# Feed-forward stage: GpSimd's addition of b2 to a group put one step later, behind the power of the following group

**Profile.** How to read it: one execution, slowest core, us unless ns; L and a number is a source line. 1 busy time by engine, 2 the same in 40 slices (tenths; PEclk the granted TensorE clock), 3 DMA queues, 4 the chain that set the end, 5 groups by cost and what they waited for, 6 DMA issues and landing times. The chain is left out here.

```text
span 1029.0 us, 23777 instructions
## 1 busy us (share of the span) xinstructions
PE 894.9 (87%) x6119; PEld 803.8 (78%) x6119; DVE 629.3 (61%) x2044; ACT 610.1 (59%) x1292; POOL 668.9 (65%) x598
## 2 busy tenths in 40 slices
PE   5898999999999997978978898875499999999991
PEld 2797888888888985867866777664399999999991
DVE  3677888888888874665546666665144444444450
ACT  2565666766676645665577777762255555555550
POOL 4755665675656625444416777777378888888875
PEclk9699999999999998999998766665699999999996
DMA  7455556565565505000022222222255555555543
GB/s 200 129 130 135 152 142 165 148 155 140 152 159 145 146 8 197 2 0 1 2 67 84 83 82 85 84 65 83 64 69 71 71 72 68 71 70 71 70 61 28
DMA packets 125485, 95.89 MB, mean 93 GB/s; under 512 B 31778, under 2 KB 117795, under 8 KB 125283
## 3 DMA queue, kind: packets, MB, share of 16 engines
q1 hardware_dynamic: 100354, 76.78, 27.9%
q0 software_dynamic: 24960, 18.11, 13.2%
q10 hardware_dynamic: 128, 0.53, 0.3%
HBM read 56.95 MB, written 40.69 MB: 95 GB/s over the span
## 5 line engine op out<-in xcount | busy, mean ns | idle before, releaser
L1870 POOL DMA_INDIRECT out<-d_y,d_numbers x144 | 227.7, 1581 | 60.6 <-issue 38.3
L733 PEld LDWEIGHTS a_psO<-a_vx,a_probsT 128*128 128x128 f32 x1280 | 158.6, 196 | 31.7 <-POOL a_vx L387 15.6
L733 PE MATMUL a_psO<-a_vx,a_probsT 128*128 128x72 f32 x1280 | 165.7, 278 | 17.1 <-POOL a_vx L387 16.3
L374 POOL TENSOR_TENSOR a_kbd<-a_kfour,par 128x1232 fp32r<-128x1232 f32 x64 | 143.2, 2269 | 52.8 <-DMA a_kfour<-k_parts 52.8
L1936 ACT ACTIVATE d_hT<-d_psU,d_w 128x256 f32<-128x256 f32 x288 | 130.4, 473 | 66.7 <-PE d_psU L1976 62.4
L1985 PEld LDWEIGHTS d_psY<-d_w,d_hT 128*128 128x128 f32 x1152 | 150.9, 192 | 7.3
L1344 POOL DMA_INDIRECT rows<-c_drow,c_slot x128 | 123.9, 968 | 42.6 <-issue 38.1
L1985 PE MATMUL d_psY<-d_w,d_hT 128*128 128x128 f32 x1152 | 151.5, 275 | 0.0
L1976 PE MATMUL d_psU<-d_xT,d_w 128*128 128x256 f32 x576 | 149.8, 383 | 0.9 <-ACT d_xT L1930 0.9
L472 DVE TENSOR_REDUCE a_most<-a_psS 128x8 f32<-128x616 f32 x128 | 101.2, 791 | 35.8 <-PE a_psS L708 35.5
L611 ACT ACTIVATE a_probs<-a_shifted 128x616 f32<-128x616 f32 x128 | 91.4, 714 | 50.8 <-DVE a_shifted L476 50.5
(11 more groups left out here) (213 smaller groups left out, 1541.7 us busy)
## 6 DMA issues: line engine op xcount, KB each, us to landing
a_qfour<-q_parts SPq DMA_DIRECT2D x128, 128.0 KB, 2.9
a_kfour<-k_parts SPq DMA_DIRECT2D x64, 154.0 KB, 3.1
d_xt<-rows SPq DMA_DIRECT2D x72, 130.0 KB, 2.3
W<-weights SPq DMA_DIRECT2D x8, 578.0 KB, 6.9
X<-x_in SPq DMA_DIRECT2D x16, 256.0 KB, 2.9
q_parts<-a_qh SPq DMA_DIRECT2D x16, 256.0 KB, 3.2
q_parts<-a_ql SPq DMA_DIRECT2D x16, 256.0 KB, 2.2
out<-X SPq DMA_DIRECT2D x16, 256.0 KB
```

The source lines that it names most:

```text
L374: nc.gpsimd.tensor_tensor(kbd[p][:, b].rearrange("p j (h k) -> p j h k", k=KEYS), k4[:, :, b * KEYS:(b + 1) * KEYS].unsqueeze(2).to_broadc ...
L733: last = mm(psO[:, half * 128:half * 128 + VALUES], probsT[u % 2][:, c * 128:(c + 1) * 128], vx[p][:, c, 2 * b + half, 0:VALUES], start=c ...
L1870: nc.gpsimd.indirect_dma_start(out, bass.IndirectOffsetOnAxis(ap=numbers[k][:, j:j + 1].bitcast(U32), axis=0), y[k][:, j, :], None, comput ...
```

**Old kernel.**

- median of three runs: 1027.9 us (1024.88 to 1032.1)
- profiled execution: its time, its span: 1030.83 us, 1029.0 us
- PE (TensorE) busy over the span: 894.9 us, 87%
- POOL (GpSimd) busy: 668.9 us, 65%
- DVE (VectorE) busy: 629.3 us, 61%
- ACT (ScalarE) busy: 610.1 us, 59%
- mean granted clock of TensorE: 0.909 of full speed

**Reference program.**

```python
def _layernorm(x, axis=-1, eps=1e-05):
    m = jnp.mean(x, axis=axis, keepdims=True)
    v = jnp.var(x, axis=axis, keepdims=True)
    return (x - m) / jnp.sqrt(v + eps)

def _L0_ffn_ref(x, W1, b1, W2, b2):          # W1 (512, 128), W2 (128, 512)
    h = jnp.einsum('bsd,fd->bsf', x, _ternary(W1)) + b1
    h = jax.nn.gelu(h, approximate=False)
    return jnp.einsum('bsf,df->bsd', h, _ternary(W2)) + b2

x = x + _L0_xattn_ref(_layernorm(x), ctx_1024, ctx_1024, ...)
x = x + _L0_ffn_ref(_layernorm(x), L0_ffn_W1, L0_ffn_b1, L0_ffn_W2, L0_ffn_b2)   # here
x = x + _L1_xattn_ref(_layernorm(x), ctx_1024, ...)
x = x + _L1_ffn_ref(_layernorm(x), ...)
```

**Change tried.** GpSimd's `norm` is cut in two: the power stays in `norm`, and the addition of b2, with its wait for the four `xn` of the group, becomes `add_b2`. In step g GpSimd did `next_norm(g - 2)`, then the power of g+4, then b2 of g+4. Now it does the power of g+4, then `next_norm(g - 2)`, then b2 of g+3. Ahead of the loop b2 of a group likewise comes after the power of the following one. The other engines' programs are as they were.

```diff
@@ def norm(g, p):
                     if later(g, 2):
                         pool.wait_ge(xn_done, GB * (g - 1))
                     nc.gpsimd.tensor_tensor(rstd[p][:], veps[:], halves[:, 0:GB], ALU.pow).then_inc(rstd_done, 1)
+
+                def add_b2(g):
                     pool.wait_ge(xn_done, GB * g + GB)
                     nc.gpsimd.tensor_tensor(xg(g), xg(g), P("b2").unsqueeze(1).to_broadcast([128, GB, D]),
                                             ALU.add).then_inc(b2_added, 1)
@@
                 def step(g, p):
+                    if has(g, 4):
+                        norm(g + 4, p)
                     if type(g) is not int or g >= 2:
                         next_norm(g - 2, p)
-                    if has(g, 4):
-                        norm(g + 4, p)
+                    if has(g, 3):
+                        add_b2(g + 3)
 
                 for g in range(4):
                     norm(g, g % 2)
+                    if g:
+                        add_b2(g - 1)
                 over_groups(pool, step)
```

**Effect.** Run time went down by 1.4%.

The changed kernel takes 1013.7 us (median of four runs, 1012.8 to 1016.1) against 1029.3 us for four runs of the kernel before (the forecast started from 1027.9 us, the median of three): a ratio of 0.986, with a 95% interval from 0.9825 to 0.9895. The prediction was 1014.5 us.

What follows compares the result with a forecast made beforehand. A closed chain through GpSimd was taken to bound the feed-forward loop, and TensorE once it opened. Saving 7.5 x (7.95 - 6.1) = 14 us, nearly whole at the end, from 1027.9 us, it forecast 1014.5 us, range 1007 to 1022 us.

Steps and rivals of the forecast that it cites:

- The chain: Feed-forward loop: GpSimd's b2 addition and two powers, then VectorE's offset and ScalarE's xn, form one round trip of 7.89 us.
- The sum: Feed-forward loop, 430 to 490 us: 7.5 groups x (7.95 - 6.1) = 14 us saved.
- two of its terms: Feed-forward loop: 7.5 groups in the 60 us, and a group falling from 7.95 to 6.1 us.
- The 6.1 us that were allowed for a lap: Feed-forward loop: a group after the change, from TensorE's 5.9 us with an allowance because ScalarE's 5.2 us comes close.
- the two ends of the stage hardly move: Feed-forward stage before 410 us and at its end, where no norm is left: hardly any change in time.
- GpSimd was still ahead from 410 to 430 us: Early feed-forward stage: GpSimd ahead, TensorE busy 19.94 of 20 us with 149 matmuls, hence 5.9 us a group.
- the statistics which the power needs are there about a step earlier: Feed-forward loop after the change: the power for group g+4 finds its statistics ready about a step earlier.
- lost behind the stage: Stage after feed-forward: it starts when TensorE has finished, so the gain should reach the end nearly whole.
- The clock: Feed-forward stretches that were read: clock at 0.98 or 1.00, so nothing to win or lose there.

**Why the prediction was right.**

The main cause is one wait, together with what stood behind it. In the kernel before, GpSimd waited for a group's last xn before it added b2, and behind that wait stood the addition, the power for the norm of the next stage, and the power for the next group. ScalarE can only begin the next xn once that power is there, so GpSimd, VectorE and ScalarE took turns in a closed loop of 7.89 us a lap (from one addition of b2 to the next, one lap a group), while TensorE idled in each lap. When only this wait was taken away, with every operation of GpSimd left in its old place and order (b2 added into a copy of x), the kernel took 1014.1 us against 1025.1 us for the kernel before, and its feed-forward stage 112.2 us, as in the changed kernel with 112.0 us; before it was 126.7 us.

*The chain was named rightly.* The prediction read it from a lap of the timeline: b2, the next stage's power and this norm's power on GpSimd, then the offset, then xn, with 2.12 us of idle time on ScalarE and 1.37 us on TensorE. GpSimd held that lap from the start of its addition at 455.61 us to the offset at 459.62 us, 4.0 of 7.9 us. An extra power of 1.0 us on GpSimd in each lap shows the link directly: it made the kernel before 16.8 us slower, of which 13.5 us lie between the first and the last of the 16 additions, and the changed one no slower (1010.5 us).

*The order of the two norms was not needed.* The change also puts the power ahead of the next stage's norm. With that order put back and b2 alone one step later, the kernel took 1012.4 us and the stage 112.4 us. So the later addition is enough by itself. Whether it would also have been enough to leave b2 in its step and move only the next stage's norm to between the power and the wait, no run tried. Two laps of the kernel before suggest that it would have won much of the gain: from 419.05 to 425.20 us, when the next stage's norm had not yet begun, a lap with the same wait took 6.15 us, and the lap after it, with that norm in it, 7.41 us.

*The sum came out right, but two of its terms were off in opposite directions, and that they cancelled is luck.* It took 7.5 groups between 430 and 490 us, from 7.95 to 6.1 us each, for 14 us; the stage lost 14.7 us. The gain of a group was less than these 1.85 us, and more than 7.5 groups gained. The two timelines, of the kernel before and of the changed one, show this by additions of b2 (POOL) and by VectorE's additions of `down` (DVE), which mark the end of a group, here of the third and the fourteenth:

```profile
424.33 0.69 DVE L987 TENSOR_TENSOR X<-X,b_psY 128x512 f32<-128x512 f32 x1
...
432.61 1.28 POOL L898 TENSOR_TENSOR X<-X,par 128x512 f32<-128x512 f32 x1 [3.62 <-ACT b_xn L1000]
...
459.62 0.16 DVE L937 SCALAR_TENSOR_TENSOR b_offset<-b_mv,b_rstd 128x4 f32<-128x4 f32 x1 [1.29 <-POOL b_rstd L896]
...
494.81 1.27 POOL L898 TENSOR_TENSOR X<-X,par 128x512 f32 x1 [3.74 <-ACT b_xn L1000]
...
507.49 0.69 DVE L987 TENSOR_TENSOR X<-X,b_psY 128x512 f32<-128x512 f32 x1 [1.16 <-PE b_psY L1062]
```

```profile
422.43 0.69 DVE L993 TENSOR_TENSOR X<-X,b_psY 128x512 f32<-128x512 f32 x1
...
429.90 1.28 POOL L900 TENSOR_TENSOR X<-X,par 128x512 f32<-128x512 f32 x1
...
436.04 1.28 POOL L900 TENSOR_TENSOR X<-X,par 128x512 f32<-128x512 f32 x1
...
480.43 1.28 POOL L900 TENSOR_TENSOR X<-X,par 128x512 f32<-128x512 f32 x1
...
491.36 0.69 DVE L993 TENSOR_TENSOR X<-X,b_psY 128x512 f32<-128x512 f32 x1 [1.26 <-PE b_psY L1068]
```

Between the same two additions of b2, eight laps took 62.2 us before (432.61 to 494.81) and 50.5 us after (429.90 to 480.43): 7.78 and 6.32 us a lap, a gain of 1.46 us. The 6.1 us that were allowed for a lap were met only in the steps that the kernel writes out one after the other (6.14 us, 429.90 to 436.04), not in those that it runs as a program loop (6.23 and 6.53 us in turn). Against that, the third addition of `down` is 1.9 us earlier after the change, of which 1.4 us is the earlier start of the stage, and the fourteenth is 16.1 us earlier. So 14.2 us were gained over eleven groups, 1.3 us each on average. That the two ends of the stage hardly move was right: 0.5 us were gained up to the third group and none behind the fourteenth. That the forecast time came within 0.8 us of the measured one is luck too, as four runs of the changed kernel lie 3.3 us apart.

*Two steps of the reading were wrong without harm.* The prediction said that GpSimd was still ahead from 410 to 430 us. It was not: GpSimd waited 3.6 to 4.1 us for the last xn before each addition there, and an extra power of 1.0 us made a lap of 6.15 us 7.12 us long. TensorE was busy all the same, for 19.94 of 20 us, because the next stage's norm had not yet begun to take its turn and such a lap is about TensorE's own pace (6.14 us in the changed kernel, where TensorE waits least). The prediction also said that the statistics which the power needs are there about a step earlier. They are not: in the changed kernel GpSimd waits 2.3 to 2.5 us for them before the power of each such lap. It does no harm, as the power is still done before VectorE forms the offset, which no longer waits for it.

*Nothing was lost behind the stage.* The stage that follows began 16.1 us earlier and the span ended 17.8 us earlier. The clock played little part: the granted clock from 430 to 490 us was 0.98 of full speed (2.4 GHz) before and 1.00 after. By an estimate from this and the 49.13 us that TensorE was busy there before, it can have been worth 1 us at most.

The Trainium skill, in "Perfetto Trace Analysis", section "Optimization Strategy", tells the reader to find the gaps of the engine that one is optimising for and the semaphore that it waits for in them, and to make that dependency start sooner or complete faster. This case agrees: from 430 to 490 us TensorE was busy for 49.13 of 60 us, the gaps led back through ScalarE and VectorE to one wait on GpSimd, and with the next power no longer behind that wait TensorE was busy for 59.09 of 60 us.

**What to carry to other kernels.**

When several engines wait for each other in a loop, follow one lap from an operation to its next occurrence, and ask of each wait on the way whether what stands behind it really needs it. An operation with a late input and no urgent reader, such as the addition of a bias here, belongs behind the operations that the next group's start depends on, or gets a buffer of its own so that it waits for nobody. An extra operation of known length on an engine tells whether that engine is in the loop: here 1.0 us more on GpSimd showed almost in full in each lap while GpSimd was a link (13.5 us over 15 laps), and not at all once it had slack.

**What the runs showed of the hardware.**

VectorE and GpSimd got in each other's way at one place. In the kernel that adds b2 into a copy without a wait, the first offset, a VectorE operation on 128x4 elements with both inputs in SBUF, the chip's main on-chip memory, met an addition of GpSimd that had begun 0.06 us earlier, and ended with it. GpSimd's and VectorE's rows from that kernel's timeline:

```profile
391.05 1.26 POOL L902 TENSOR_TENSOR b_xb<-X,par 128x512 f32<-128x512 f32 x1
391.11 1.22 DVE L941 SCALAR_TENSOR_TENSOR b_offset<-b_mv,b_rstd 128x4 f32<-128x4 f32 x1 [1.41 <-POOL b_rstd L901]
```

It took 1.22 us; the median of all 16 in that kernel is 153 ns. The Trainium skill, in "SBUF — State Buffer", section "Who interferes with whom", says that a VectorE instruction with two inputs in SBUF contends with a GpSimd instruction that reads SBUF, over a pair of ports that is an exclusive lock, and that the order of issue decides who blocks. This row agrees. VectorE's split, a tensor_tensor with one input in PSUM, the memory that TensorE writes, took 691 to 693 ns in all 32 cases of the kernels before and after; one of them, at 395.87 us of the changed kernel, ran wholly inside a GpSimd addition (395.35 to 396.63 us). The collision came once in the stage and did not touch the loop.

Beside a power on 128x4 elements, whose inputs lie in SBUF too, the traces show no such wait. In the changed kernel an offset began 0.56 us after the power and ended 0.3 us before it, in its usual time:

```profile
481.94 1.02 POOL L911 TENSOR_TENSOR c_rstd<-b_next_veps,halves 128x4 f32<-128x4 f32 x1
...
482.50 0.15 DVE L943 SCALAR_TENSOR_TENSOR b_offset<-b_mv,b_rstd 128x4 f32<-128x4 f32 x1
```

So as it is worded the rule holds here for the long addition and not for the short operands of a power; what makes the difference no run shows.

A power on 128x4 elements takes GpSimd 1.01 us, an addition of the same size 0.20 us and the addition on 128x512 elements 1.28 us. So two powers on four numbers per partition made up half of the 4.0 us that GpSimd held of a lap of 7.89 us in the kernel before.
